# The row maximum of an attention kernel in items of 512 columns through four one-bank slots, instead of 1024 columns through two two-bank slots

### What is the reference?

```python
Q, K, V = ...                                  # 16 heads, 2048 rows, 8 channels each
term2 = jnp.einsum('bhqd,kd->bhqk', Q, r)
scores = (term1 + term3 + _rel_shift(term2 + term4)) / jnp.sqrt(dk)
attn = jax.nn.softmax(scores, axis=-1)         # the maximum of every row is taken away in it
out = jnp.einsum('bhqk,bhkd->bqhd', attn, V).reshape(B, S, H * dv)
...
x = _layernorm(x + attention); x = _layernorm(x + experts)
```

### What does the change do?

An item of the maximum covers 512 columns instead of 1024, so there are 68 maximum items in a head instead of 34, each with its own wait, its own reduction on VectorE and its own signal. The same four banks hold them as four slots of one bank. The matmuls and their shapes stay the same; in `pe_head` about one item now goes ahead of every score tile. The lead is 12 items instead of 6. The first operation of the chain behind a maximum becomes a reduction over four partial maxima. The items of the output projection hold three tiles instead of six, so that there are six of them.

```diff
-PAIRS = 2 * T + 2
-LEAD = 6
+PAIRS = NC * T + NC
+LEAD = 12
+MSLOTS = 4
...
-        items.insert(PAIRS - LEAD + (2 if h + 2 < NH else 0), ("rows", 1, 0))
+        items.insert(PAIRS - LEAD + (MSLOTS if h + 2 < NH else 0), ("rows", 1, 0))
...
-OUT_TILES = 6
+OUT_TILES = 3
...
-LAST_AT = {"next": (8, 12, 16, 20), "out": (54, 59, 64)}
+LAST_AT = {"next": (8, 12, 16, 20), "out": (54, 56, 59, 61, 64, 66)}
...
+        mx_slot = [mx_ps[i // 2][:, (i % 2) * BANK:(i % 2 + 1) * BANK] for i in range(MSLOTS)]
...
-        red = sa("red", [P, 3, T, 2])
+        red = sa("red", [P, 3, T, NC])
...
-                t, half = j // 2, j % 2
-                for b in range(2):
-                    kc = 2 * half + b
-                    left = min(max(t - TPC * kc, 0), TPC) * P
...
+                t, kc = j // NC, j % NC
+                left = min(max(t - TPC * kc, 0), TPC) * P
...
-                        pe_item(pe, hd, items[at], base + at, (even + at) % 2)
+                        pe_item(pe, hd, items[at], base + at, (even + at) % MSLOTS)
...
-                seq(nc.vector.tensor_tensor(m_a[:, s], red[:, s, :, 0], red[:, s, :, 1], ALU.max), 1)
+                seq(nc.vector.reduce_max(m_a[:, s], red[:, s], AX.X), 1)
...
-                if kind == "max" and j < 2 * T:
-                    nc.vector.reduce_max(red[:, s, j // 2, j % 2:j % 2 + 1], bank[:, :],
-                                         AX.X).then_inc(mx_read, 1)
+                if kind == "max" and j < NC * T:
+                    nc.vector.reduce_max(red[:, s, j // NC, j % NC:j % NC + 1], bank, AX.X).then_inc(mx_read, 1)
...
-                pe.sem_inc(mx_read, 2)
+                pe.sem_inc(mx_read, MSLOTS)
...
-                    pe_item(pe, Head(0), item, i, i % 2)
+                    pe_item(pe, Head(0), item, i, i % MSLOTS)
```

More of the change, by code:

```diff
@@ L71 @@
 FIRST_ITEMS = [("max", 0, j) for j in range(PAIRS)] + [("rows", 0, 0)] + [("max", 1, j) for j in range(LEAD)]
-VALUES_AT = (2, 4, 8)
-NEXT_SCORES_AT = 16
-SIDE_AT = 22
-LAST_AT = {"next": (8, 12, 16, 20), "out": (54, 59, 64)}
+VALUES_AT = (4, 8, 16)
+NEXT_SCORES_AT = 32
+SIDE_AT = 44
+LAST_AT = {"next": (8, 12, 16, 20), "out": (54, 56, 59, 61, 64, 66)}
 NEXT_ADDED_AT = 48
@@ L248, in max_tile @@
                 s = hd.slot
-                if j >= 2 * T:
-                    for b in range(2):
[L252 to L259, removed]
-                    return last
@@ L261, in max_tile @@
-                t, half = j // 2, j % 2
-                for b in range(2):
-                    kc = 2 * half + b
-                    left = min(max(t - TPC * kc, 0), TPC) * P
[L265 to L277, removed]
+                if j >= NC * T:
+                    nc.tensor.matmul(bank, id_b[:], mk_low4[:], start=True, stop=True)
+                    for i in range(TPC):
+                        t = TPC * (j - NC * T) + i
+                        last = nc.tensor.matmul(bank[:, i * P:(i + 1) * P], q_low[s][0:SCORE, t * P:(t + 1) * P],
+                                                k_low[s][0:SCORE, t * P:(t + 1) * P],
+                                                start=False, stop=True, skip_group_check=True)
+                    return last
@@ new lines, in max_tile @@
+                t, kc = j // NC, j % NC
+                left = min(max(t - TPC * kc, 0), TPC) * P
+                k0 = kc * BANK
+                if left:
+                    last = nc.tensor.matmul(bank[:, 0:left], q_low[s][0:SCORE, t * P:(t + 1) * P],
+                                            k_low[s][0:SCORE, k0:k0 + left], start=True, stop=True)
+                if left < BANK:
+                    last = nc.tensor.matmul(bank[:, left:BANK], q_up[s][0:UP_MAX_ROWS, t * P:(t + 1) * P],
+                                            k_up[s][0:UP_MAX_ROWS, k0 + left:k0 + BANK], start=True, stop=True)
+                    if t // TPC == kc:
+                        last = nc.tensor.matmul(bank[:, left:left + P], id_b[:], mk_up[:],
+                                                start=False, stop=True, skip_group_check=True)
@@ L284, in pe_item @@
                 of = hd.plus(ahead)
-                bank = mx_ps[slot]
+                bank = mx_slot[slot]
                 if kind == "max" and of.h == 0:
@@ L289, in pe_item @@
                         pe.wait_ge(first_half, 12 * 16)
-                    if j == T - 2:
+                    if j == NC * (T // 2 - 1):
                         pe.wait_ge(other_half, 12 * 16)
@@ L309, in pe_item @@
                     for t in range(j, min(j + OUT_TILES, T)):
-                        o = (t - j) // 3 * BANK + (t - j) % 3 * WIDE
+                        o = (t - j) * WIDE
                         last = nc.tensor.matmul(bank[:, o:o + WIDE], num[:, t * P:(t + 1) * P], wo_most[:],
@@ L430, in dve_item @@
                 of = hd.plus(ahead)
-                bank, s = mx_ps[slot], of.slot
+                bank, s = mx_slot[slot], of.slot
                 dve.wait_ge(mx_full, number + 1)
-                if kind == "max" and j < 2 * T:
-                    nc.vector.reduce_max(red[:, s, j // 2, j % 2:j % 2 + 1], bank[:, :],
-                                         AX.X).then_inc(mx_read, 1)
+                if kind == "max" and j < NC * T:
+                    nc.vector.reduce_max(red[:, s, j // NC, j % NC:j % NC + 1], bank, AX.X).then_inc(mx_read, 1)
                 elif kind == "max":
-                    t0 = 8 * (j - 2 * T)
-                    nc.vector.reduce_max(red_d[:, s, t0:t0 + 8], bank.rearrange("p (t k) -> p t k", k=P),
+                    t0 = TPC * (j - NC * T)
+                    nc.vector.reduce_max(red_d[:, s, t0:t0 + TPC], bank.rearrange("p (t k) -> p t k", k=P),
                                          AX.X).then_inc(mx_read, 1)
                     if j == PAIRS - 1:
-                        dve.wait_ge(mx_read, number + 3)
+                        dve.wait_ge(mx_read, number + 1 + MSLOTS)
                         dve_maximum(dve, of)
                 elif kind == "out":
[L444 to L450, removed]
+                    t1 = min(j + OUT_TILES, T)
+                    ins = nc.vector.tensor_tensor(yx[:, j:t1], yx[:, j:t1],
+                                                  bank[:, 0:(t1 - j) * WIDE].rearrange("p (t c) -> p t c", c=WIDE),
+                                                  ALU.add)
                     ins.then_inc(mx_read, 1)
@@ L464, in dve_head @@
                     if item[0] != "next":
-                        dve_item(dve, hd, item, base + i, (even + i) % 2)
+                        dve_item(dve, hd, item, base + i, (even + i) % MSLOTS)
             def dve_normalise(dve, c, number):
@@ L498, in act_next @@
                 act.wait_ge(mx_full, number + 1)
-                nc.scalar.activation(nxt[:, c * BANK:(c + 1) * BANK], mx_ps[even][:, 0:BANK], ACT.Exp,
+                nc.scalar.activation(nxt[:, c * BANK:(c + 1) * BANK], mx_slot[even], ACT.Exp,
                                      scale=SCALE).then_inc(mx_read, 1)
@@ L514, in act_head @@
                         if item[0] == "next" and n == last_head_at(item) + 3:
-                            act_next(act, base + at, (even + at) % 2, item[2])
+                            act_next(act, base + at, (even + at) % MSLOTS, item[2])
             def pool_values(pool, of):
@@ L568, in place_maximum @@
                 s = of.slot
-                sp.wait_ge(mx_read, item_of_rows(of) + 3)
+                sp.wait_ge(mx_read, item_of_rows(of) + 1 + MSLOTS)
                 for dst, r0 in ((q_low[s], SCORE), (q_up[s], UP_MAX_ROWS)):
@@ L623, in all_heads @@
                 for h in range(NH):
-                    step(eng, Head(h), item_base(h) % 2)
+                    step(eng, Head(h), item_base(h) % MSLOTS)
             def wait_keys(eng):
@@ L832, in _ @@
                 pe.wait_ge(last_normed, 1)
-                pe.wait_ge(mx_read, item_base(NH) + 2)
+                pe.wait_ge(mx_read, item_base(NH) + MSLOTS)
                 pe.wait_ge(s_read, NH * TILES + NC)
@@ L999, in _ @@
                 for i, item in enumerate(FIRST_ITEMS):
-                    if i == NEXT_SCORES_AT + 4:
+                    if i == NEXT_SCORES_AT + 2 * MSLOTS:
                         dve.wait_ge(s_next_full, 1)
@@ L1004, in _ @@
                         dve.wait_ge(s_next_set, 1)
-                    dve_item(dve, Head(0), item, i, i % 2)
+                    dve_item(dve, Head(0), item, i, i % MSLOTS)
                 all_heads(dve, dve_head)
```

### Where does the old version spend its time?

The page is one execution under the profiler, slowest core; times in us unless marked ns, Lnnn a source line. Parts: engine busy times, 40 slices in busy tenths (PEclk is TensorE's granted clock), DMA queues, the critical chain, the costliest instruction groups (busy, mean ns, idle before and its releaser), DMA issues. The chain is left out here.

```text
span 1141.3 us, 19334 instructions
## 1 busy us (share of the span) xinstructions
PE 1025.1 (90%) x6802; PEld 438.0 (38%) x6818; DVE 796.0 (70%) x1049; ACT 693.0 (61%) x1325; POOL 220.1 (19%) x463
## 2 busy tenths in 40 slices
PE   6597999999999999999999999999998981899990
PEld 2263333333333334333333333333333231456650
DVE  5668778787888777777887887887774638223225
ACT  6312776777777676767776777767676754233332
POOL 6100111111111111111111111111111110455540
PEclk9757999999999999999999999999999995899995
DMA  8461020202011020102010110102020006111103
GB/s 218 49 191 43 1 53 1 53 3 51 6 48 32 23 52 2 52 2 53 2 52 22 32 43 12 53 1 53 3 65 10 5 2 258 30 41 40 38 33 113
DMA packets 23237, 52.53 MB, mean 46 GB/s; under 512 B 8460, under 2 KB 10892, under 8 KB 22248
## 3 DMA queue, kind: packets, MB, share of 16 engines
q1 hardware_dynamic: 18056, 42.35, 13.6%
q0 software_dynamic: 3936, 7.62, 2.6%
q10 hardware_dynamic: 1152, 1.35, 0.4%
HBM read 35.30 MB, written 12.98 MB: 42 GB/s over the span
## 5 line engine op out<-in xcount | busy, mean ns | idle before, releaser
L509 ACT ACTIVATE probs<-s_ps 128x512 f32<-128x512 f32 x1088 | 584.4, 601 | 256.9 <-PE s_ps L344 138.5
L434 DVE TENSOR_REDUCE red<-mx_ps 128x1 f32<-128x1024 f32 x512 | 601.5, 1219 | 154.2 <-PE mx_ps L271 108.9
L371 PE MATMUL pv_ps<-probs,v_head 128*32 128x512 f32 x2048 | 273.3, 606 | 0.5 <-POOL probs L533 0.5
L271 PE MATMUL mx_ps<-k_up,q_up 111*128 111x512 bf16 (+3 forms) x640 | 195.8, 361 | 16.4 <-DMA q_up<-split 15.0
L533 POOL TENSOR_SCALAR_AFFINE_SELECT probs<-probs 128x128 f32<-128x128 f32 x256 | 75.6, 295 | 637.1 <-ACT probs L509 635.9
L344 PE MATMUL s_ps<-q_up,k_up 114*128 114x512 bf16 (+3 forms) x640 | 191.5, 350 | 1.5 <-ACT probs L509 1.5
L268 PE MATMUL mx_ps<-k_low,q_low 96*128 96x512 bf16 (+2 forms) x576 | 166.8, 353 | 12.6 <-DVE red L434 12.4
L347 PE MATMUL s_ps<-q_low,k_low 99*128 99x512 bf16 (+3 forms) x576 | 174.1, 346 | 2.4 <-ACT probs L509 2.0
L268 PEld LDWEIGHTS mx_ps<-k_low,q_low 96*128 96x128 bf16 x576 | 51.0, 98 | 128.1 <-issue 65.2
L344 PEld LDWEIGHTS s_ps<-q_up,k_up 114*128 114x128 bf16 x640 | 60.9, 98 | 94.6 <-ACT probs L509 47.8
L347 PEld LDWEIGHTS s_ps<-q_low,k_low 99*128 99x128 bf16 x576 | 55.4, 97 | 83.0 <-ACT probs L509 46.7
(11 more groups left out here) (219 smaller groups left out, 724.2 us busy)
## 6 DMA issues: line engine op xcount, KB each, us to landing
o_scratch<-o_head SPq DMA_DIRECT2D x13, 256.0 KB, 3.2
wg<-gate_cols SPq DMA_DIRECT2D x1, 2048.0 KB, 8.1
wu<-up_cols SPq DMA_DIRECT2D x1, 2048.0 KB, 12.6
wd<-down_cols SPq DMA_DIRECT2D x1, 2048.0 KB, 9.4
back<-y_rows SPq DMA_DIRECT2D x4, 512.0 KB, 5.2
q_scratch<-split SPq DMA_DIRECT2D x1, 1536.0 KB, 6.8
r_scratch<-split SPq DMA_DIRECT2D x1, 1536.0 KB, 9.9
k_scratch<-split SPq DMA_DIRECT2D x1, 1536.0 KB, 13.0
```

The lines of the kernel that those rows point to most:

```text
L271: last = nc.tensor.matmul(bank[:, o + left:o + BANK], q_up[s][0:UP_MAX_ROWS, t * P:(t + 1) * P], k_up[s][0:UP_MAX_ROWS, k0 + left:k0 + BAN ...
L371: last = nc.tensor.matmul(bank[32 * c:32 * c + 32, :], v_head[s][:, kb, :], src, start=(kb == 0), stop=True, skip_group_check=True)
L434: nc.vector.reduce_max(red[:, s, j // 2, j % 2:j % 2 + 1], bank[:, :], AX.X).then_inc(mx_read, 1)
L509: nc.scalar.activation(probs[:, n % PER_GROUP], score_bank(hd, n)[:], ACT.Exp, scale=SCALE).then_inc(s_read, 1)
```

### How long did it take before?

| | |
|---|---|
| time, median of 3 runs | 1143.34 us (1143.18 to 1144.86) |
| the profiled execution: time, span | 1143.09 us, 1141.3 us |
| TensorE busy | 1025.1 us, 90% |
| VectorE busy | 796.0 us, 70% |
| ScalarE busy | 693.0 us, 61% |
| from 330 to 840 us (510 us, heads): TensorE, VectorE, ScalarE busy | 499.33, 407.48, 363.93 us |
| granted TensorE clock from 330 to 840 us, share of full speed | 1.00 |
| from 60 to 110 us (50 us, most of `FIRST_ITEMS`): TensorE, VectorE busy | 43.36, 37.27 us |
| L434 TENSOR_REDUCE 128x1 from 128x1024, x512 | 601.5 us busy, 1219 ns each |
| L449 TENSOR_TENSOR 128x512 from the accumulator memory, x39 | 26.8 us busy, 687 ns each |

### What happened to the run time?

Faster: a run takes 2.2% less time than it did.

The kernel after takes 1117.78 us (median of 4 runs, 1117.63 to 1118.26) beside 1143.26 us of the kernel before in the same comparison: a ratio of 0.9776, 95% interval 0.9759 to 0.9793. The forecast was 1139 us, 1127 to 1152.

What follows compares the result with a forecast made beforehand. The prediction took TensorE to set the pace in the heads, busy 499 of 510 us. Its terms -9 (slot waits), +3 (before the heads) and +2 (waits and signals) made -4 us, so 1139 us, range 1127 to 1152.

Steps and rivals of the forecast that it cites:

- The rival: In the heads: a 512-column item costs VectorE 0.69 us, VectorE becomes the pace, about 1155 us; chance of slower 0.28.
- before the heads, +3 us expected: Before the heads: VectorE, busy 38.0 of about 44 us, pays a fixed part for 40 more items, about +3 us.
- The heads: -9 us expected: In fifteen heads: half-size slots come free sooner, removing some of TensorE's about 16 us of slot waits, about -9 us.
- The share: In the heads: some 60% of TensorE's about 16 us of waits for a free slot were expected to go.
- The cost of more waits and signals on TensorE: On TensorE: 34 extra waits and signals a head may cost 2 us in all.
- VectorE's cost of an item: On VectorE: a guessed fixed part of about 0.08 us, so a 512-column item adds about 0.61 us.

### Why was the prediction wrong?

**The main cause.** TensorE's order is fixed and four banks are all that the maximum pass has, so TensorE lost time wherever VectorE had not yet emptied the slot that came next. Reductions of 512 columns free a slot after half the time, and with them these waits are gone: a head took 51.82 us before and 50.59 us after the change, which in thirteen whole heads is 16.0 of the 25.2 us. Shown by the runs: with only the reductions and slots halved, and TensorE's old order put back inside the heads, a head took 50.57 us and the kernel 0.9819 of the time of before; with only the order made finer and the reductions left at 1024 columns the kernel took 1.0492 of it; and when the old reductions simply read half of their columns, a head took 50.52 us. VectorE held TensorE up though it was busy only 407 of 510 us. The change added to its work (441 of 510 us) and still removed the waits, because these depend on when a single item is done and not on how much VectorE has to do. Of the other gains, 6.0 us lie before the heads and about 5 us at their end; the work behind them lost 1.9 us.

The Trainium skill has a rule for such an engine in "Perfetto Trace Analysis", section "Optimizing Scalar/DVE Operations": "If Scalar/Vector aren't saturated, but are causing bubbles on other engines, breaking up instructions may allow work to be completed sooner." By that rule the trace agrees: VectorE at 80% before, 87% after, and no row left in TensorE's waits of the heads.

**What was right.** TensorE sets the pace in the heads, the change touches its waits for slots there, VectorE stays under TensorE's pace with 68 items a head, and the direction. The rival, in which VectorE becomes the pace, did not come: 512-column reductions last 683 ns each, about the 0.69 us that it took, but they overlap, and 15 in a row took 9.06 us, 0.60 each.

**The step that failed with the wrong sign: before the heads, +3 us expected, -6.0 us measured.** The forecast took VectorE to be working there almost without a break and charged it for 40 more items. But the timeline shows it idle five times between reductions, for 0.30, 1.09, 0.99, 0.34 and 0.65 us, because it was waiting for whole items of 1024 columns. The row that the forecast read said so: 38.0 us of work and 11.4 us of idle time make 49.4 us, not the "about 44" that it set against the 38.0, and only 6.1 of the 11.4 us are one long wait, for the next columns' inputs. After the change 0.22 us are left of the 3.37, and the rows of head 0 are ready 3.3 us earlier, at 92.7 us instead of 96.1; with the halved reductions in the old order they came at 92.5 us, with the finer order and reductions of 1024 columns at 98.7, so the halved reductions bring them forward. The other 2.7 us come between those rows and the first product with the values. There TensorE is busy 14.16 of 15.30 us before and 12.62 of 12.70 us after: about 1.1 us is idle time that went, all of it waits for slots, and 1.5 us is busy time at a higher granted clock, 0.63 of full speed instead of 0.57. Why the clock rose earlier was not tested.

**The heads: -9 us expected, -21.1 us measured.** The kind of wait was right; its size and share were not, and one term was missing.
- The share. The forecast let 60% of 16 us of waits go, a guess; in the view of TensorE's waits none is left.
- The waits themselves. The view of waits gave 12.8 us in twelve heads, 1.07 each; the change removed 1.23 us a head. The view counts from the modelled end of the matmul before, which reaches past the moment at which the next one could start. The wait for `rows`, the item that turns the finished maximum into rows, shows it: two score matmuls start at 562.21, a 512-column matmul of a run follows the one before it after 0.22 us (two take 0.60, one 0.38), so `rows` could start at 562.65 and starts at 563.26. That is a gap of 0.61 us; the view has 0.46.
- The end of the heads, about 5 us, had no term in the forecast. Some 3.2 us of it lie around the last `rows`, which waits for VectorE's whole chain of small operations. TensorE's stall there fell from 2.34 to 0.86 us, and the granted clock in the 4.4 us around it rose from 0.64 to 1.00. This is the work of the finer order: with the halved reductions in the old order the stall was 2.01 us and the clock 0.61. Another 1.1 us lie beside the output projection, between the starts of the sixth group of products from the end and of the last: 15.27 us before and 14.18 after. It was 14.19 us with halved slots in the old order and 15.27 us in the kernel before with half of the columns read, so this gain goes with the smaller items of the output projection. The remaining 0.9 us lie ahead of the last `rows` and were not followed.

**The cost of more waits and signals on TensorE: +2 us expected, from no row, and none found.** The finer order has twice as many changes between the two kinds of tile, and a head is as long with it (50.59 us) as without (50.57 us).

**VectorE's cost of an item** was about right. From 330 to 840 us its busy time rises from 407.48 to 441.43 us; by the length of a head that is 41.4 and 43.8 us, so 34 more items cost 2.4 us, 0.07 us each, where 0.08 was guessed. The same section of the Trainium skill names an overhead of about 125 ns for an operation of this engine on the accumulator memory; by it 34 items would cost 4.25 us as an estimate. The trace differs, with 2.4 us, and decides.

### What carries over to other kernels?

When an engine in fixed order writes buffers that another empties, look at the time from "item begun" to "slot free", not at the other engine's share of busy time: cut the items to half and the same memory gives twice the slots, each free sooner, for about 0.07 us of work per added item here. Cut producer, reduction and release together: the finer order with the old, wide release made this kernel 4.9% slower. And read a wait of TensorE from the starts of the matmuls around it; the view of waits showed 1.07 us a head where 1.23 us were won.

### What did the runs show of the hardware?

Reductions from the accumulator memory that stand back to back overlap so far that halving them costs little: 15 of 512 columns took 9.06 us where each alone lasts 0.68 us, and 7 of 1024 columns took 8.32 us where each lasts 1.22 us. From one start to the next that is 0.60 us for a half and 1.18 us for a whole.

Single stalls of TensorE in the midst of dense work, at the last `rows`: after 2.34 us in the kernel before, 2.01 us with halved reductions in the old order and 2.35 us with half of the columns read, the granted clock over 4.4 us was 0.64, 0.61 and 0.66 of full speed; after 0.86 us in the changed kernel it was 1.00. The group of products behind the first of these stalls took 1.63 instead of 1.07 us.
